# Scores grouped ahead of the masks, keys and bias rows spread over 128 lanes, in a four-layer gated cross-attention block

**Trace summary.** One profiled execution on the slowest core, in us unless ns is written; L12 is line 12 of the kernel. 1 busy time (PEld: TensorE's weight loads), 2 busy tenths in 40 slices (PEclk: granted clock), 3 DMA queues, 4 the chain that ended last, 5 costly groups with the idle time before them and its releaser, 6 DMA issues. The chain is left out here.

```text
span 4081.0 us, 97777 instructions
## 1 busy us (share of the span) xinstructions
PE 3119.8 (76%) x35196; PEld 2533.6 (62%) x35196; DVE 2677.4 (66%) x6240; ACT 1882.9 (46%) x5146; POOL 1146.1 (28%) x1081
## 2 busy tenths in 40 slices
PE   4887699992399999399994289952286399998993
PEld 3665577771278888388883167741165377777882
DVE  4777578776755555477776878868743577674556
ACT  3776577771133433255662067741022256663330
POOL 6882433323144444583002000012043500000000
PEclk9998799995599999699997599975598699998998
DMA  3441000002177776341000000011065100000001
GB/s 109 145 145 47 2 1 0 0 1 96 73 211 228 228 227 191 104 136 57 0 0 15 0 7 4 3 58 51 33 180 143 56 5 0 0 1 4 0 0 44
DMA packets 149152, 265.74 MB, mean 65 GB/s; under 512 B 14414, under 2 KB 98190, under 8 KB 148990
## 3 DMA queue, kind: packets, MB, share of 16 engines
q1 hardware_dynamic: 123246, 221.12, 16.6%
q0 software_dynamic: 25744, 42.45, 5.0%
HBM read 195.89 MB, written 67.63 MB: 65 GB/s over the span
## 5 line engine op out<-in xcount | busy, mean ns | idle before, releaser
L897 ACT CAST a_pT_hi<-bank 77x512 f16<-77x512 f32 (+1 forms) x704 | 412.6, 586 | 462.2 <-PE bank L736 458.9
L908 ACT ACTIVATE a_exp<-bank,a_shift 128x77 f32<-128x77 f32 (+1 forms) x2048 | 554.5, 353 | 34.5 <-DVE a_shift L1019 31.1
L1049 DVE TENSOR_TENSOR a_pT_lo<-bank,a_pT_hi 77x512 f16<-77x512 f32 (+1 forms) x704 | 478.5, 680 | 38.6 <-ACT a_pT_hi L897 32.7
L1019 DVE TENSOR_REDUCE a_shift<-bank 128x4 f32<-128x308 f32 (+2 forms) x576 | 314.1, 545 | 259.4 <-PE bank L413 119.9
L736 PE MATMUL bank<-ident,a_exp 128*77 128x128 f32 (+1 forms) x2816 | 467.6, 290 | 0.0
L391 POOL TENSOR_TENSOR norm_tmp<-mean_var,consts 128x32 f32<-128x32 f32 x8 | 1.9, 235 | 1208.0 <-DVEq L370 1208.0
L411 PE MATMUL bank<-a_v_hi,a_pT_hi 77*128 77x17 f16 (+2 forms) x2816 | 302.1, 180 | 39.0 <-DVE a_pT_lo L1049 38.5
L736 PEld LDWEIGHTS bank<-ident,a_exp 128*77 128x77 f32 (+1 forms) x2816 | 310.1, 148 | 32.4 <-issue 0.2
L413 PE MATMUL bank<-a_v_hi,a_pT_lo 77*128 77x17 f16 (+2 forms) x2816 | 298.2, 179 | 0.0
L412 PE MATMUL bank<-a_v_lo,a_pT_hi 77*128 77x17 f16 (+2 forms) x2816 | 297.9, 179 | 0.0
L1695 ACT ACTIVATE m_silu<-bank 128x256 f32<-128x256 f32 x304 | 116.8, 384 | 386.4 <-PE bank L413 381.2
(11 more groups left out here) (437 smaller groups left out, 10256.2 us busy)
## 6 DMA issues: line engine op xcount, KB each, us to landing
h_resident<-l0e_split SPq DMA_DIRECT2D x20, 1536.0 KB, 6.9
weights<-l0e_split SPq DMA_DIRECT2D x20, 1536.0 KB, 6.5
w_stage<-in_w_l0e SPq DMA_DIRECT2D x72, 256.0 KB, 2.9
l0e_split<-expert_split SPq DMA_DIRECT2D x72, 256.0 KB, 2.5
h_resident<-l2e_split SPq DMA_DIRECT2D x16, 1024.0 KB, 5.4
h_resident<-l0e_split SPq DMA_DIRECT2D x20, 768.0 KB, 4.7
weights<-l0e_split SPq DMA_DIRECT2D x20, 768.0 KB, 4.7
w_stage<-in_w_l2e SPq DMA_DIRECT2D x48, 256.0 KB, 2.9
```

What stands on the lines that cost most here:

```text
L897: nc.scalar.copy(pt[u % 2][0][0:kw, :], c.bank[2 + u % 2][0:kw, :]).then_inc(p_hi, 1)
L908: last = nc.scalar.activation(e[s % 2][:, i * w:(i + 1) * w], src[:, i * w:(i + 1) * w], ACT.Exp, bias=shift[:, s % 2, i:i + 1], scale=1.0)
L1019: nc.vector.tensor_reduce(shift[:, u % 2, 0:nh], src, AX.X, ALU.max, negate=True).then_inc(top_done, 1)
L1049: nc.vector.tensor_tensor(pt[u % 2][1][0:kw, :], c.bank[2 + u % 2][0:kw, :], pt[u % 2][0][0:kw, :], ALU.subtract).then_inc(p_lo, 1)
```

**Timings so far.**

| what | value |
|---|---|
| median time of 3 runs | 4073.71 us (4072.69 to 4087.21) |
| profiled execution | 4082.77 us, span 4081.0 us |
| TensorE matmul busy | 3119.8 us (76%) |
| VectorE busy | 2677.4 us (66%) |
| ScalarE busy | 1882.9 us (46%) |
| GpSimd busy | 1146.1 us (28%) |

**Reference program.**

```python
# L0, L2: 16 heads of 16, biases on q, k, v, o; L1: 16 heads of 64; L3: 16 heads of 64 that share one key and value head
q, k, v = split_heads(x @ Wq + bq), split_heads(context @ Wk + bk), split_heads(context @ Wv + bv)
scores = einsum('bhqd,bhkd->bhqk', q, k) * scale     # L0 adds -100 * mask, L2 clips to +-100 and masks
out = einsum('bhqk,bhkd->bhqd', softmax(scores), v) @ Wo + bo
# in L0's feed-forward part: self-attention, 16 heads of 16, 256 keys
scores = where(triu(ones(S, S), k=1), -inf, q @ k.T * scale)
...
x = x + tanh(g_xattn[i]) * xattn_i(layernorm(x), context, ...)
x = x + tanh(g_ffn[i]) * ffn_i(layernorm(x), ...)
```

**Patch.** The key tiles of the cross-attentions get twice the chunks: each head has a chunk of its own over 128 lanes, its keys in its own half and zeros in the other, written once per stage by GpSimd. A head's scores then are a matmul over 128 lanes against both heads' queries. The copies into the key tiles, one instruction over 128 lanes before, are now two over 64 lanes each. The bias rows and the ones against them cover 128 lanes, 126 of them zero in the bias. In the causal stage all score matmuls of a unit come first, and its mask matmuls after them.

```diff
-    c.rows = [sb(f"bias_rows_{i}", [2, 4 * DIM], F16) for i in range(2)]
+    c.rows = [sb(f"bias_rows_{i}", [P, 4 * DIM], F16) for i in range(2)]
-    c.ones_rows = sb("ones_rows", [2, P], F16)
+    c.ones_rows = sb("ones_rows", [P, P], F16)
...
+            for i in range(2):
+                nc.vector.memset(c.rows[i][:], 0.0).then_inc(zeroed, 1)
...
-        k_chunks = 1 if a.shared_kv else HEADS // 2
+        padded = not a.causal
+        k_chunks = (1 if a.shared_kv else HEADS // 2) * (2 if padded else 1)
...
+        def own_keys(x, i, ch, n, cols=slice(None)):
+            return x[64 * i:64 * i + 64, 2 * ch + i:2 * (ch + n) - 1 + i:2, cols]
...
+            for x in kt[0] + kt[1] if padded else []:
+                for i in range(2):
+                    nc.gpsimd.memset(x[64 * i:64 * i + 64, 1 - i::2, :], 0.0).then_inc(keys_zeroed, 1)
+            if padded:
+                pool.wait_ge(keys_zeroed, 4 * len(q_parts))
...
+                    if padded:
+                        qp = [x[:, h // 2, q_cols] for x in qt[b.off % 2]]
+                        kp = [x[:, h % 2 if a.shared_kv else h, k_cols] for x in kt[b.off % 2]]
                     if wide:
                         last = three_products(nc, out, qp, kp)
                     else:
-                        diagonal = a.causal and k == t
-                        last = nc.tensor.matmul(out, qp[0], kp[0], start=True, stop=not diagonal)
-                        if diagonal:
-                            last = nc.tensor.matmul(out, big_id[:], future[:], start=False, stop=True)
+                        last = nc.tensor.matmul(out, qp[0], kp[0], start=blk == 0 or not a.causal, stop=not a.causal)
+                if a.causal:
+                    for blk, h, k in blocks(u):
+                        if k == t:
+                            last = nc.tensor.matmul(c.bank[u % 2][:, blk * kw:(blk + 1) * kw], big_id[:], future[:],
+                                                    start=False, stop=blk == 3)
...
-                        nc.scalar.mul(kt[par][0][:, 0, :], src[:, 0:KEYS], a.k_factor)
+                        for i in range(2):
+                            nc.scalar.mul(kt[par][0][64 * i:64 * i + 64, i, :], src[64 * i:64 * i + 64, 0:KEYS], a.k_factor)
...
-                        last = nc.vector.tensor_copy(flat(kt[par][0][:].bitcast(F32)), src[:, 0:8 * kc // 2])
+                        words = src[:, 0:8 * kc // 2].rearrange("p (c n) -> p c n", c=8)
+                        for i in range(2):
+                            last = nc.vector.tensor_copy(own_keys(kt[par][0][:].bitcast(F32), i, 0, HEADS // 2),
+                                                         words[64 * i:64 * i + 64])
...
```

More of the change, by code:

```diff
@@ L160, in prepare @@
         stat_done = sem("stat_done")
-        const, selected = sem("const"), sem("selected")
+        const, selected, zeroed = sem("const"), sem("selected"), sem("zeroed")
         full, hi_done, free = sem("full"), sem("hi_done"), sem("free")
@@ L185, in _ @@
             pool.wait_ge(const, 8)
+            pool.wait_ge(zeroed, 2)
             prep_weights(nc, c, pool, c.first_weights)
@@ L553, in attention @@
         done = {name: sem(f"{name}_done") for name, _, _, _ in a.jobs}
+        keys_zeroed = sem("keys_zeroed")
         s_full = sem("scores_full")
@@ L699, in scores @@
                 t, h0, nh, kts = units[u]
+                if u == 0 and padded:
+                    pe.wait_ge(keys_zeroed, 4 * len(q_parts))
                 wait(pe, clip_done if a.clip_mask is not None else exp_done, b.count(nu, u - 1))
@@ L963, in heads_out @@
                         ch = 4 * int(what[1])
-                        nc.scalar.mul(flat(kt[par][0][:, ch:ch + 4, :]), src[:, 0:4 * KEYS], a.k_factor).then_inc(hi[what], 1)
+                        for i in range(2):
+                            last = nc.scalar.mul(own_keys(kt[par][0], i, ch, 4),
+                                                 src[64 * i:64 * i + 64, 0:4 * KEYS].rearrange("p (c n) -> p c n", c=4), a.k_factor)
+                        last.then_inc(hi[what], 1)
                     elif what[0] == "v":
@@ L1111, in tails_out @@
                     elif what == "kv":
-                        tail(what, kt[par][1][:, 0, :], src[:, 0:KEYS], kt[par][0][:, 0, :], a.k_factor)
+                        for i in range(2):
+                            own = slice(64 * i, 64 * i + 64)
+                            tail(what, kt[par][1][own, i, :], src[own, 0:KEYS], kt[par][0][own, i, :], a.k_factor)
                         last = nc.vector.tensor_tensor(v[par][1][0:KEYS, 0, 0, 0:dh], src[0:KEYS, 128:192],
@@ L1120, in tails_out @@
                         ch = 4 * int(what[1])
-                        x_hi, x_lo = (flat(x[:, ch:ch + 4, :]) for x in kt[par])
-                        last = tail(what, x_lo, src[:, 0:4 * KEYS], x_hi, a.k_factor)
+                        for i in range(2):
+                            x_hi, x_lo = (own_keys(x, i, ch, 4) for x in kt[par])
+                            last = tail(what, x_lo, src[64 * i:64 * i + 64, 0:4 * KEYS].rearrange("p (c n) -> p c n", c=4), x_hi,
+                                        a.k_factor)
                     elif what[0] == "v":
```

**Predicted.** TensorE was taken to bound the five attention stages mostly, VectorE next. Removed switches of 45, 92 and 70 us gave about 207 us off TensorE; two thirds, 140 us, were to arrive: 3935 us, range 3880 to 4000.

**Outcome.** Change in run time: -1.4%.

The kernel takes 4019.88 us after the change (4018.53 to 4036.01), against 4073.71 us: a ratio of 0.9858, 95% interval 0.9813 to 0.9903. That is 54 us less, and not the 139 us forecast. The profiled execution after took 4018.53 us.

A forecast was written before the change was run, and what follows sets the result against it.

The forecast's parts named there:

- a switch between matmuls of different lane counts: TensorE in the attention stages: each switch costs about 0.1 us in each direction, about 0.11 in the causal stage.
- the sum: TensorE, five attention stages: 45 us from bias products, 92 from cross-attention scores, 70 from causal switches, about 207 us.
- the allowance: Five attention stages: not all of the 207 us off TensorE arrives; two thirds taken, 140 us.
- VectorE's free quarter: Five attention stages: VectorE has only a quarter free; the shortest, 16-wide stages will run into it.
- 10 to 15 us in each of the four cross-attentions: Key copies cut into two half-height instructions of the same width: perhaps 10 to 15 us more VectorE per cross stage.
- the 45 us forecast off TensorE: Bias products in the attentions: 224 of them lose two switches each, 45 us.
- The way named for a slower outcome, 4110 us: Attention stages: TensorE waits for VectorE, its clock drops, longer key copies delay scores; 4110 us; chance of slower 0.03.

**Why the prediction was wrong.**

The forecast was 139 us faster, at 3935 us (3880 to 4000); the kernel took 4019.88 us, 54 us faster than 4073.71. The main cause of the shortfall of 85 us is the copies of the keys cut into two halves of 64 lanes: with the scores over 128 lanes and whole copies the kernel took 3955.08 us, and with only the copies cut again 4000.86 us. That is 46 us. TensorE's stops at a loop branch are 12 us more (4007.84 us with the wait for the zeroed keys moved out of TensorE's program, 4019.88 with it there), zeroing and padding 7 at most, and 20 are missing even with whole copies.

- That a switch between matmuls of different lane counts costs 0.1 us was right. The bias product and the scores behind it started 0.21 us apart before and 0.11 us after, and TensorE's busy time fell by 193 us where the sum said 207.

- The failed step is the allowance. The forecast let two thirds of the 207 us arrive: a third, some 68 us, was to cover everything that holds TensorE up, the longer key copies and the zeroing included, judged by VectorE's free quarter of these stages. About 153 us did not arrive. 86 of them were missing already with whole copies (121 us arrived, 0.58 and not 0.67), and the part of it that was traced is TensorE waiting for VectorE: for the low parts of the probabilities 30 us more in the causal stage (12.9 before, 42.7 after) and 15 more in L0's attention (14.6 before, 29.2 with whole copies). The cut copies, the stops, the zeroing and the padding took the others.

- As work for VectorE the longer copies were not taken too small: it became 37 us busier in all, 19 of them in L1's attention, where 10 to 15 us in each of the four cross-attentions had been said. What was missed is that TensorE stands waiting for the copy, so that its length goes into the time in full. In L2's attention, whose heads are 16 wide, that wait is 1.30 us per sequence with one copy and 1.80 with two, and a sequence takes 20.39 and 20.89 us. VectorE's free share does not measure this: with whole copies 24% of L0's attention and 27% of L1's were free on it, and the cut lengthened them by 13 and 17 us all the same. How these two numbers are made up is not shown.

- Which parts of the change arrived was not forecast. The masks grouped behind their scores, alone, took the kernel from 4076.15 to 4040.36 us. The bias rows over 128 lanes, alone, took it to 4048.16 us: 28 of the 45 us forecast off TensorE, nearly all in the attentions of L0, L1 and L2 (10, 6 and 11 us). Together the two make 64 us, more than the whole change. The padded keys, as built, gained 10 us in L3's attention and none in L0's and L2's; in L1's they gained 3 us without the stops (516.9 against 520.1 with the bias rows alone) and lost 9 with them (529.0).

- Not foreseen at all: the extra waits moved the loop of L1's attention four instructions on in TensorE's program, and three of its five returns to the start then stood for 13.2 us together, up to 4.65 us each, while 47 instruction packets came in that stage instead of 20. Moving the waits to ScalarE restored 20 packets and cut the stage from 529.0 to 516.9 us. The Trainium skill (Runtime: NRT & Kernel Launch, section Instruction fetch mechanics) says that instructions are refilled in blocks of 16 KiB, and that a taken branch whose target is not in the window of two pages held at the time waits for a fetch. This trace agrees on the blocks and the place: 0.77 MB in 47 packets is 16.4 KB each, and the stops stand at the branch. It does not agree that every such branch waits: the loop has 1711 instructions, more than two such blocks (256 each, by that section), and before the change it returned five times without a stop. Why a shift of four decides it stays open; no run here varied the shift alone over more places.

- The way named for a slower outcome, 4110 us, had two parts. That the longer copies delay the scores came true, as told. That the granted clock falls to its lower level through a good part of these stages came only in small: in the steady part of L0's attention it went from 0.94 to 0.89, and in L2's two of twelve sequences took 1.2 us more at 0.92, where with whole copies none did. With idle matmuls added to L0's attention its clock was 0.98 and its time the same, 359.9 against 360.3 us; what the clock alone takes there stays open.

**What to carry to other kernels.**

Count the switches between matmuls of different lane counts: at 0.1 us each, grouping equal ones cost nothing on the other engines here and was the largest part of this gain. Before work is moved off the engine that sets the pace, find per stage what that engine will then wait for, and charge in full whatever lengthens it; the free share of the other engine does not tell. A copy cut by lanes costs twice its time. By the two runs with whole and cut copies, a padded layout that had no need of the cut would be worth about 46 us here.

**What was not expected of the hardware.**

- That an instruction over 64 lanes takes as long as the same over 128 was counted on for VectorE, and holds on ScalarE too: 483 and 479 ns for the copy of 320 words on VectorE, 425 and 427 ns for the key scaling on ScalarE. The groups of ScalarE, before and after:

```profile
L964 ACT ACTIVATE a_kT_hi<-bank 128x308 f16<-128x308 f32 x32 | 13.7, 427 | 8.8 <-PE bank L413 8.8
```

```profile
L991 ACT ACTIVATE a_kT_hi<-bank 64x308 f16<-64x308 f32 x64 | 27.2, 425 | 8.9 <-PE bank L417 8.4
```

- A loop of TensorE that returned without a stop in every iteration stopped in three of five returns once its start lay four instructions later (13.2 us together), and in all five when it lay 388 later. Its length was 1711 instructions each time.
